# Zero rows filled in below the last 48 weight rows of the routed experts' down projection

### What does this kernel compute?

```python
# x: tokens of width H = 256; E = 8 experts, K = 2, inner width I = 176
probs = softmax(x @ Wr);  topk_w, topk_idx = top_k(probs, 2);  topk_w /= topk_w.sum(-1)
g = einsum('bsh,ehi->besi', x, Wg)          # 256 -> 176
u = einsum('bsh,ehi->besi', x, Wu)          # 256 -> 176
h = silu(g) * u
y = einsum('besi,eih->besh', h, Wd)         # 176 -> 256
out = einsum('bse,besh->bsh', combine, y)   # combine: the two weights of each token
```

### Which lines change?

The weights of rows 128 to 175 of the down projection are padded on the host with 80 zero rows to 128, the three buffers that hold them get 128 partitions, and the second `mm3` of `down` takes all 128 rows of the hidden tile's second half and of the weights.

```diff
-        draw = m.sb("draw", [IMR, E * D])
-        dwh, dwl = m.sb("dwh", [IMR, E * D], F32R), m.sb("dwl", [IMR, E * D], F32R)
+        draw = m.sb("draw", [P, E * D])
+        dwh, dwl = m.sb("dwh", [P, E * D], F32R), m.sb("dwl", [P, E * D], F32R)
...
                     mm3(pe, out, (hh[:, s, 0:P], hl[:, s, 0:P]), weights[0], True, False)
-                    mm3(pe, out, (hh[0:IMR, s, P:2 * P], hl[0:IMR, s, P:2 * P]), weights[1], False, True).then_inc(y_done, 1)
+                    mm3(pe, out, (hh[:, s, P:2 * P], hl[:, s, P:2 * P]), weights[1], False, True).then_inc(y_done, 1)
...
+def _tall(a):
+
+    return np.concatenate([a, np.zeros((P - a.shape[0], a.shape[1]), np.float32)])
...
-        "wd2": np.ascontiguousarray(v["L0_ffn_Wd"][:, P:].transpose(1, 0, 2)).reshape(IMR, E * D),
+        "wd2": _tall(np.ascontiguousarray(v["L0_ffn_Wd"][:, P:].transpose(1, 0, 2)).reshape(IMR, E * D)),
```

### What did one profiled run look like?

One profiled execution on the slowest core, in us unless ns is written; L12 is line 12 of the kernel. 1 busy time (PEld: TensorE's weight loads), 2 busy tenths in 40 slices (PEclk: granted clock), 3 DMA queues, 4 the chain that ended last, 5 costly groups with the idle time before them and its releaser, 6 DMA issues. The chain is left out here.

```text
span 1291.6 us, 18534 instructions
## 1 busy us (share of the span) xinstructions
PE 1187.7 (92%) x5842; PEld 954.5 (74%) x5842; DVE 705.4 (55%) x1533; ACT 442.4 (34%) x871; POOL 436.7 (34%) x454
## 2 busy tenths in 40 slices
PE   6999999999999983999997358999999999999997
PEld 5787878787777862888886236787878787878776
DVE  4336353544536355566664145667676767665652
ACT  4332323222232311433332134535353535352421
POOL 0213222222223120766662314343434343422232
PEclk9999999999999995899998579999999999999998
DMA  5011010000010001344443202121202021200000
GB/s 203 1 46 30 21 30 25 25 25 25 25 46 11 23 5 48 117 131 135 127 130 82 89 22 68 33 66 30 70 29 69 30 67 32 66 25 33 1 33 17
DMA packets 52153, 67.57 MB, mean 52 GB/s; under 512 B 5819, under 2 KB 44497, under 8 KB 52049
## 3 DMA queue, kind: packets, MB, share of 16 engines
q1 hardware_dynamic: 45569, 49.00, 12.0%
q0 software_dynamic: 6528, 17.83, 5.1%
HBM read 44.79 MB, written 22.02 MB: 52 GB/s over the span
## 5 line engine op out<-in xcount | busy, mean ns | idle before, releaser
L825 POOL TENSOR_TENSOR p_hl<-p_s,p_hh 128x512 fp32r<-128x512 f32 x64 | 84.1, 1315 | 350.2 <-ACT p_hh L583 350.2
L674 DVE TENSOR_TENSOR p_s<-p_s,p_pair 128x512 f32<-128x512 f32 x64 | 43.9, 686 | 151.3 <-ACT p_s L578 150.2
L1822 POOL TENSOR_TENSOR p_cl<-p_s,p_ch 128x512 fp32r<-128x512 f32 (+1 forms) x48 | 68.5, 1427 | 169.3 <-ACT p_ch L1536 169.2
L578 ACT ACTIVATE p_s<-p_pair 128x512 f32<-128x512 f32 x64 | 38.3, 598 | 233.8 <-PE p_pair L108 233.8
L1682 DVE TENSOR_TENSOR p_s<-p_s,p_pair 128x512 f32<-128x512 f32 (+1 forms) x96 | 65.2, 684 | 93.8 <-ACT p_s L1531 90.5
L1822 POOL TENSOR_TENSOR p_ml<-p_mx,p_mh 128x512 fp32r<-128x512 f32 (+1 forms) x48 | 66.5, 1388 | 111.6 <-ACT p_mh L1541 111.6
L106 PE MATMUL p_pair<-w_xl,w_wh 128*128 128x512 f32 x256 | 102.2, 399 | 0.0
L107 PE MATMUL p_pair<-w_xh,w_wl 128*128 128x512 f32 x256 | 101.2, 395 | 0.0
L108 PE MATMUL p_pair<-w_xh,w_wh 128*128 128x512 f32 x256 | 101.1, 395 | 0.0
L1531 ACT ACTIVATE p_s<-p_pair 128x512 f32<-128x512 f32 (+1 forms) x96 | 57.2, 596 | 107.1 <-PE p_pair L108 105.8
L1843 POOL DMA_INDIRECT w_xraw<-y,p_places x64 | 65.9, 1030 | 78.2 <-DVE p_xc L1637 64.9
(11 more groups left out here) (321 smaller groups left out, 3242.0 us busy)
## 6 DMA issues: line engine op xcount, KB each, us to landing
y<-p_yb SPq DMA_DIRECT2D x72, 128.0 KB, 1.9
p_stage<-w SPq DMA_DIRECT2D x36, 121.5 KB, 2.5
w_xraw<-xT SPq DMA_DIRECT2D x8, 512.0 KB, 3.8
h<-p_rows SPq DMA_DIRECT2D x8, 512.0 KB, 3.2
p_xc<-x SPq DMA_DIRECT2D x8, 512.0 KB, 4.5
x<-p_xc SPq DMA_DIRECT2D x8, 512.0 KB, 3.0
p_yo<-x SPq DMA_DIRECT2D x8, 512.0 KB, 3.9
out<-p_yo SPq DMA_DIRECT2D x8, 512.0 KB, 3.0
```

What stands on the lines that cost most here:

```text
L578: nc.scalar.activation(s[:, c % 2, :], pair[c % 2][0][:, :], ACT.Silu).then_inc(s_done, 1)
L674: nc.vector.tensor_tensor(s[:, c % 2, :], s[:, c % 2, :], pair[c % 2][1][:, :], ALU.mult).then_inc(h_done, 1)
L825: nc.gpsimd.tensor_tensor(hl[:, c % RING, :], s[:, c % 2, :], hh[:, c % RING, :], ALU.subtract).then_inc(h_lo, 1)
L1822: nc.gpsimd.tensor_tensor(out, a, b, ALU.subtract).then_inc(sem, 1)
```

### How long did it take before?

| what | value |
|---|---|
| median of three runs | 1293.06 us (1288.55 to 1293.57) |
| the profiled execution, its span | 1293.51 us, 1291.6 us |
| TensorE matmuls busy, share of the span | 1187.7 us, 92% |
| VectorE, ScalarE, GpSimd busy | 705.4, 442.4, 436.7 us |
| second phase (from the issue of its first load to its last copy of a product) | 511.2 to about 705.4 us |
| load of the 48 weight rows (`draw`), 384 KB | issued at 511.2 us, landed 4.6 us after its issue |
| four loads of 512 KB in other phases, median from issue to landing | 3.0 to 4.5 us |

### What was expected?

The prediction took TensorE, busy without a gap, to set the pace of the second phase's 72 tiles. Its terms, -21 + 3 + 2, gave about -16 us and 1277 us, 8 in 10 between 1268 and 1286 us.

### What happened to the run time?

The edit saved 1.7% of the run time.

| | before | after |
|---|---|---|
| median | 1291.52 us (1288.55 to 1293.57, 4 runs) | 1269.16 us (1267.57 to 1270.76, 4 runs) |
| ratio, 95% interval | | 0.9829 (0.9803 to 0.9854) |
| the profiled execution, its span | 1293.51 us, 1291.6 us | 1269.02 us, 1267.2 us |
| matmuls of TensorE, 600 to 650 us | 325 | 371 |
| load of the weight rows, from issue to landing | 384 KB, 4.6 us | 1024 KB, 4.8 us |

The account below looks back on a forecast made before the run.

Parts of the forecast that it names:

- the two costs set against it: Against the second-phase gain: 3 us for the larger weight load at the start, 2 us for the chain through ScalarE and VectorE.
- Products of 48 rows are no cheaper: Second phase, TensorE: two neighbouring products of 48 rows start 0.12 us apart, so fewer rows save no time.
- The long steps around the 48 rows: Second phase, TensorE: steps of 0.20 to 0.23 us into and out of the 48-row products; 128 rows give back 19 to 24 us.
- The loss arises where the row count changes: Second phase, TensorE: weights cannot be loaded ahead while another row count is being worked on; 0.27 to 0.34 us a tile.
- The load that grows from 384 to 1024 KB: Start, before ScalarE's copy and VectorE's split: the larger load adds 3 us, 7.7 us at most in proportion to its 4.6 us.
- A shorter TensorE turn: Second phase: tightens the chain through ScalarE and VectorE from one tile's SiLU to its down product; 2 us allowed.
- The strongest way to the other side: 0.20 us steps come from the operand change: nothing won, longer load costs 3 to 8 us, 1296 to 1301 us.

### Why was the prediction right, and where its sizes were off?

The main cause. Before the change each tile had three products of 48 rows between products of 128 rows, and at each switch between the two row counts TensorE stalled: the load of the next operand that it holds began 0.20 us behind the start of the product in front, not together with it, and the next product no earlier than that load. That cost 0.316 us a tile in two switches, 22.8 us over 72 tiles, at a stage whose pace TensorE alone set. With 128 rows throughout, the time fell from 1291.52 to 1269.16 us. With the larger load kept and 48 rows multiplied it was 1293.33 us; with twice as many switches it was 1320.86 us. The forecast of 1277 us, 1268 to 1286, had this mechanism and held, near its lower end: the gain was sized well, and the two costs set against it came to almost nothing.

- *Products of 48 rows are no cheaper, so filling up costs no TensorE time.* Right: neighbours of equal height start 0.12 us apart with 48 rows and 0.11 to 0.13 with 128. The Trainium skill, page TensorE: Matmul & The Clock Gate, section LDWEIGHTS (loading the stationary operand), says that a weight load's time goes by its columns and not by its rows. By that rule the trace agrees: 183 to 186 ns with 48 rows, 187 to 189 with 128 (medians).
- *The long steps around the 48 rows are lost time, 0.27 to 0.34 us a tile, 19 to 24 us.* Right in place and size: 0.316 us and 22.8 us, as means 0.19 us on the way in (forecast: 0.19) and 0.12 us on the way out (forecast: 0.08 to 0.15).
- *The loss arises where the row count changes.* Too wide. With 96 rows between products of 128 the kernel took 1269.77 us, as fast as with 128; with 64 rows it took 1293.24 us, as slow as with 48. So 96 goes with 128, and 48 with 64; products of 22 rows in the third phase stall against 64 (0.32 to 0.33 us a step in place of 0.23), so, the number type aside, which changes there too, a further border lies below the half. The Trainium skill, page TensorEngine Tiling (Array Packing), section Key Properties, says that "Changing tiling mode (not just tile) drains the TensorE", and the same page's section Available Configurations lists modes of 128, 64 and 32 rows. If a product counts to the smallest of these modes that holds its rows, which the page does not say, the runs agree with that rule, at 0.158 us a switch here; the page has no price, and no run here shows the drain itself. That the weights could not be loaded ahead, as the forecast read it, is what the loads show at every switch; whether this is the cause of the stall or goes with it stays open.
- *The load that grows from 384 to 1024 KB delays the start by 3 us.* Mis-sized: it landed 4.8 us after its issue in place of 4.6, so 0.2 us. The 3 us were taken between nothing and a time in proportion to the bytes, by transfers of 512 KB elsewhere that land in 3.0 to 4.5 us (the loads among them in 3.8 to 4.5; those of 3.0 and 3.2 are stores). The bytes did not set this time: in nearly the same time the queue moved 0.65 MB before and 1.25 MB after, in 361 and 367 packets. The copies by columns stayed, as forecast: 1.90 us both times.
- *A shorter TensorE turn costs 2 us in the chain through ScalarE and VectorE.* Mis-sized, and the forecast had no row for it: nothing was given back. ScalarE's waits for the hidden transposes fell from 66.0 to 40.5 us and VectorE's waits for ScalarE's copy of them from 22.7 to 10.3, so both used up slack; TensorE's own wait for the split hidden tile stayed at 1.8 us in total, two times in each.
- *The strongest way to the other side: the long steps come from the change of operand, and nothing is won, 1296 to 1301 us.* It did not happen: the operands change at the same place after the change, and the step is 0.13 us.

The sum came out at 1277 us, 8 us too high: 2.8 us by the load, 2 by the chain, 1.8 by taking 21 where the phase gave 22.8, and 1.5 by starting from a median of 1293.06 us, where with one more run it is 1291.52; the last is noise and no error of the reasoning.

### What carries over to other kernels?

Where TensorE sets the pace, look at the starts of neighbouring matmuls and at when each weight load starts, not at the busy share: this loss stood inside 100% busy. If products of 48 or 64 rows stand between taller ones, zero rows that bring them to 96 or 128 were free in TensorE time here and saved some 0.16 us a switch; the columns of the hidden tile that meet them were zero already, and the 640 KB more, loaded once, cost 0.2 us. The third phase of this kernel has such products too, where the inner width of 704 leaves 64 rows (TensorE's matmuls there, after the change):

```profile
941.30 0.39 PE L108 MATMUL p_pair<-p_uh,w_wh 128*128 128x512 f32 x1
941.62 0.49 PE L106 MATMUL p_pa<-p_ml,w_wh 64*128 64x512 f32 x1
941.96 0.39 PE L107 MATMUL p_pa<-p_mh,w_wl 64*128 64x512 f32 x1
942.19 0.39 PE L108 MATMUL p_pa<-p_mh,w_wh 64*128 64x512 f32 x1
```

The step into them is 0.32 us and the next 0.34, where products of the same 512 columns otherwise stand 0.23 to 0.24 us apart. Filling these up was not tried; products of 22 rows stand behind some of them, and these would still be switches (0.31 us from 22 to 128 rows).

### What did the runs show of the hardware?

- 96 rows mix freely with 128 (0.12 us a step), 64 and 48 do not (0.20 to 0.23 us). 22 rows do not mix with 64 (0.32 to 0.33 us, ordinary 0.23), nor 22 columns of the held operand with 128 (0.32 us); both of these change the number type too, which by itself left the step at 0.23 to 0.24 us.
- A switch costs 0.158 us when three products of equal height follow and 0.176 us when every product switches (0.31 to 0.32 us from start to start).
- 1024 KB in 128 rows of 8 KB landed in 4.8 us, 384 KB in 48 rows of 8 KB in 4.6 us; the loads queued behind took 5.4 us in place of 4.4. The packets from issue to landing were 367 and 361, with 1.25 and 0.65 MB. What sets the time was not tried.
